# Two-layer graph network on one core: the second layer's first loads, its order check and its last chunk rearranged

### Which function is being tuned?

```python
h = relu(layernorm(x))
x = x + (relu(segment_sum((h * norm)[src], dst)) @ W.T + b)      # layer 0, norm = max(out-degree, 1) ** -0.5
h = relu(layernorm(x))
messages = segment_sum(h[src] @ W_msg.T + b_msg + edge_embed[type], dst)
gi, gh = messages @ W_ih.T + b_ih, h @ W_hh.T + b_hh             # layer 1, a GRU cell
r, z = sigmoid(gi_r + gh_r), sigmoid(gi_z + gh_z)
n = tanh(gi_n + r * gh_n)
x = x + (1 - z) * n + z * h
```

### What was edited?

It has five parts.

- The gates' weights are loaded by SP in the build, after chunk 23's own rows of types are moved (`c == CHUNKS - 2`), instead of at the head of layer 1.
- The turned rows of steps 0 and 1 (chunks 23 and 24) are copied from `hst` to `h1c` in SBUF; they are no longer written to HBM and read back. `h1c` lies in layer 0's table, so the copies wait for `used0`; and since `hst` is used again for chunk 24, ScalarE's write of it waits for the first copy.
- The destinations for the order check are loaded in layer 1 behind the turned rows of step 2 (`ORDER_AT`), and VectorE's check stands in its step 3 instead of ahead of step 1's adds.
- The last step's gates are split: the three matmuls on the old state stand ahead of the last part of the step's own product, the three on the messages behind it. The new state is made as z * old + (1 - z) * n, with the first product and 1 - z made before n is there (`last_state_vector`; they use `hst` and `aggr`).
- The last result goes out as two transfers, 112 rows by SP and 13 by ScalarE, both waiting for the result.

```diff
@@ -53,6 +53,8 @@
 
 KEY = 1025
 HSCALE = 4096.0
+
+ORDER_AT = 2
 PARTS = [(0, 13), (13, 26), (26, 38), (38, BLOCKS)]
 TBATCH = 10
 XP = 5
@@ -276,6 +278,8 @@
         hnew, at = carve(early, at, CH)
         h1c, at = carve(early, at, 2, CH)
 
+        old_part, new_share = hst[:, :], aggr[:, :]
+
         words = raw[:, :, :].rearrange("p g n -> p (g n)").bitcast(F32)
         wih_sb, whh_sb = words[:, 0:3 * D], words[:, 3 * D:6 * D]
         counted_n = work[:, 0:BLOCKS * CH // 2].bitcast(F16)
@@ -399,16 +403,22 @@
                 else:
                     sp.dma_start(ring[LO:128, par, 0:TB * CH], ring[LO:128, par, BLOCKS * CH:SLOTS * CH])\
                       .then_inc(sem("types_moved"), 16)
+                if c == CHUNKS - 2:
+                    sp.wait_ge(sem("fields"), CHUNKS)
+                    for to, a in ((wih_sb, wiht), (whh_sb, whht)):
+                        sp.dma_start(to, a).then_inc(sem("later_in"), 16)
             sp.wait_ge(sem("scaled"), 1)
             for k in range(TA):
                 sp.dma_start(tabv[1][LO + k:LO + k + 1, 0:TB, :, :], embh[TB * k:TB * (k + 1), :, :])\
                   .then_inc(sem("emb_in"), 16)
-            for k in range(CHUNKS - 2, CHUNKS):
-                sp.wait_ge(sem("hst"), k + 1)
-                sp.dma_start(h1T_d[k], hst[:, :]).then_inc(sem("h1T_out"), 16)
+
+            sp.wait_ge(sem("used0"), CHUNKS)
+            for m in range(2):
+                sp.wait_ge(sem("hst"), chunk(m) + 1)
+                sp.dma_start(h1c[:, m, :], hst[:, :]).then_inc(sem(f"h1c_in{m}"), 16)
 
         def sync_h1(sp, m):
-            sp.wait_ge(sem("h1T_out"), 16 * CHUNKS)
+            sp.wait_ge(sem("h1T_out"), 16 * (CHUNKS - 2))
             positive(sp, sem("hnew"), m - 1)
             sp.dma_start(h1c[:, m % 2, :], h1T_d[chunk(m)]).then_inc(sem(f"h1c_in{m % 2}"), 16)
 
@@ -417,15 +427,12 @@
             q = chunk(m)
             sp.dma_start(out_v[:, blocks(q), :], x_sb[P, blocks(q), :]).then_inc(sem("out"), 16)
 
+        def last_result(eng, rows):
+            eng.wait_ge(sem("result"), CHUNKS)
+            q = chunk(CHUNKS - 1)
+            eng.dma_start(out_v[rows, blocks(q), :], x_sb[rows, blocks(q), :]).then_inc(sem("out"), 16)
+
         def sync_layer1(sp):
-            sp.wait_ge(sem("fields"), CHUNKS)
-            for to, a in ((wih_sb, wiht), (whh_sb, whht)):
-                sp.dma_start(to, a).then_inc(sem("later_in"), 16)
-            sp.wait_ge(sem("used0"), CHUNKS)
-            halo = bass.AP(tensor=dst.tensor, offset=dst.offset, ap=[[PARTE, LO], [1, PARTE + 1]])
-            sp.dma_start(raw_dst[P, :], halo).then_inc(sem("dst_in"), 16)
-            sync_h1(sp, 0)
-            sync_h1(sp, 1)
             sp.wait_ge(sem("adj_out0"), 48 * 12)
             sp.wait_ge(sem("adj_out1"), 48 * 11)
             for m in range(2, CHUNKS):
@@ -435,11 +442,15 @@
                     sp.wait_ge(sem("added"), 4 * (m - 2) + j + 1)
                     sp.dma_start(ring[:, s, a * CH:b * CH], adj_d[q, :, a * CH:b * CH]).then_inc(sem(f"load{s}_{j}"), 16)
                 sync_h1(sp, m)
+                if m == ORDER_AT:
+                    halo = bass.AP(tensor=dst.tensor, offset=dst.offset, ap=[[PARTE, LO], [1, PARTE + 1]])
+                    sp.dma_start(raw_dst[P, :], halo).then_inc(sem("dst_in"), 16)
                 if m >= 4:
                     sync_result(sp, m - 4)
-            for m in range(CHUNKS - 4, CHUNKS):
+            for m in range(CHUNKS - 4, CHUNKS - 1):
                 sync_result(sp, m)
             sp.wait_ge(sem("emb_in"), 16 * TA)
+            last_result(sp, slice(0, 112))
 
 
 
@@ -835,6 +846,18 @@
             ch.wait()
             v.tensor_tensor(hnew, nn, hnew, ALU.add).then_inc(sem("hnew"), 1)
 
+        def last_state_vector(v, ch, m):
+
+            v.wait_ge(sem("z"), m + 1)
+            positive(v, sem("psO"), m)
+            ch.did(v.tensor_tensor(old_part, rz[:, 1, :], h1c[:, m % 2, :], ALU.mult))
+            ch.did(v.tensor_scalar(new_share, rz[:, 1, :], -1.0, 1.0, ALU.mult, ALU.add))
+            ch.wait()
+            v.wait_ge(sem("nn"), m + 1)
+            ch.did(v.tensor_tensor(hnew, new_share, nn, ALU.mult))
+            ch.wait()
+            v.tensor_tensor(hnew, old_part, hnew, ALU.add).then_inc(sem("hnew"), 1)
+
         def post1_out_vector(v, m):
             q = chunk(m)
             v.wait_ge(sem("psO"), m + 1)
@@ -866,7 +889,6 @@
             post0_norm_vector(v, ch, last)
             for j in range(1, 4):
                 add_counts(v, 0, j)
-            check_sorted(v, ch)
             counted = 4
             for m in range(1, last):
 
@@ -880,6 +902,8 @@
                 post1_state_vector(v, ch, m - 1)
                 add_counts(v, *parts[3])
                 post1_out_vector(v, m - 1)
+                if m == ORDER_AT + 1:
+                    check_sorted(v, ch)
                 for part in parts[4:]:
                     add_counts(v, *part)
             v.wait_ge(sem("added"), 4 * CHUNKS)
@@ -893,7 +917,7 @@
             post1_gate_vector(v, ch, last)
             v.wait_ge(sem("flag_sum"), 1)
             v.tensor_scalar(flag_i[:, :], psFlag, 0.0, None, ALU.is_gt).then_inc(sem("flag_set"), 1)
-            post1_state_vector(v, ch, last)
+            last_state_vector(v, ch, last)
             post1_out_vector(v, last)
 
 
@@ -999,7 +1023,9 @@
         def post0_hst_scalar(act, k):
             act.wait_ge(sem("psT"), k + 1)
             positive(act, sem("psM"), k)
-            positive(act, sem("h1T_out"), 16 * k)
+            positive(act, sem("h1T_out"), 16 * min(k, CHUNKS - 2))
+            if k == CHUNKS - 1:
+                act.wait_ge(sem("h1c_in0"), 16)
             act.activation(hst[:, :], psT, ACT.Copy).then_inc(sem("hst"), 1)
 
         def post0_high_scalar(act, k):
@@ -1101,6 +1127,7 @@
             for m in range(CHUNKS):
                 post1_message_scalar(act, m)
                 post1_gate_scalar(act, m)
+            last_result(act, slice(112, LO))
 
 
 
@@ -1231,25 +1258,40 @@
                 if post:
                     post(pe, CHUNKS - 2)
 
-        def post1_gates_tensor(pe, m):
-            pe.wait_ge(sem("msg"), m + 1)
+        def post1_gates_waits(pe, m):
             positive(pe, sem("z"), m)
             positive(pe, sem("nin"), m)
             if m == 0:
                 pe.wait_ge(sem("later_in"), 48)
             pe.wait_ge(sem(f"h1c_in{m % 2}"), 16 * (m // 2 + 1))
+
+        def gate_weights(w, a):
+            return w[:, D * a:D * (a + 1)]
+
+        def post1_gates_tensor(pe, m):
+            pe.wait_ge(sem("msg"), m + 1)
+            post1_gates_waits(pe, m)
             h = h1c[:, m % 2, :]
-
-            def gate(a):
-                w = slice(D * a, D * (a + 1))
-                pe.matmul(psRZ[a], wih_sb[:, w], msgs, start=True, stop=False)
-                return pe.matmul(psRZ[a], whh_sb[:, w], h, start=False, stop=True)
-
-            gate(0).then_inc(sem("psR"), 1)
-            w = slice(2 * D, 3 * D)
-            pe.matmul(psN[:, 0, :], wih_sb[:, w], msgs, start=True, stop=True)
-            pe.matmul(psN[:, 1, :], whh_sb[:, w], h, start=True, stop=True).then_inc(sem("psN"), 1)
-            gate(1).then_inc(sem("psZ"), 1)
+            pe.matmul(psRZ[0], gate_weights(wih_sb, 0), msgs, start=True, stop=False)
+            pe.matmul(psRZ[0], gate_weights(whh_sb, 0), h, start=False, stop=True).then_inc(sem("psR"), 1)
+            pe.matmul(psN[:, 0, :], gate_weights(wih_sb, 2), msgs, start=True, stop=True)
+            pe.matmul(psN[:, 1, :], gate_weights(whh_sb, 2), h, start=True, stop=True).then_inc(sem("psN"), 1)
+            pe.matmul(psRZ[1], gate_weights(wih_sb, 1), msgs, start=True, stop=False)
+            pe.matmul(psRZ[1], gate_weights(whh_sb, 1), h, start=False, stop=True).then_inc(sem("psZ"), 1)
+
+        def last_gates_old_tensor(pe, m):
+
+            post1_gates_waits(pe, m)
+            h = h1c[:, m % 2, :]
+            pe.matmul(psRZ[0], gate_weights(whh_sb, 0), h, start=True, stop=False)
+            pe.matmul(psN[:, 1, :], gate_weights(whh_sb, 2), h, start=True, stop=True)
+            pe.matmul(psRZ[1], gate_weights(whh_sb, 1), h, start=True, stop=False)
+
+        def last_gates_new_tensor(pe, m):
+            pe.wait_ge(sem("msg"), m + 1)
+            pe.matmul(psRZ[0], gate_weights(wih_sb, 0), msgs, start=False, stop=True).then_inc(sem("psR"), 1)
+            pe.matmul(psN[:, 0, :], gate_weights(wih_sb, 2), msgs, start=True, stop=True).then_inc(sem("psN"), 1)
+            pe.matmul(psRZ[1], gate_weights(wih_sb, 1), msgs, start=False, stop=True).then_inc(sem("psZ"), 1)
 
         def post1_turn_tensor(pe, m):
             pe.wait_ge(sem("hnew"), m + 1)
@@ -1286,9 +1328,11 @@
                             LAST0[h](pe, CHUNKS - 1)
                     if m and j == 1:
                         post1_gates_tensor(pe, m - 1)
+                    if m == CHUNKS - 1 and j == 2:
+                        last_gates_old_tensor(pe, m)
```

(6 more changed lines are left out.)

### Where does the old version spend its time?

The page is one execution under the profiler, slowest core; times in us unless marked ns, Lnnn a source line. Parts: engine busy times, 40 slices in busy tenths (PEclk is TensorE's granted clock), DMA queues, the critical chain, the costliest instruction groups (busy, mean ns, idle before and its releaser), DMA issues.

```text
span 925.6 us, 21030 instructions
## 1 busy us (share of the span) xinstructions
PE 848.0 (92%) x8962; PEld 756.9 (82%) x8962; DVE 772.8 (83%) x1043; ACT 502.0 (54%) x924; POOL 98.0 (11%) x77
## 2 busy tenths in 40 slices
PE   2263999999999999999999999799999999999996
PEld 2252888899888898888898888688889889888985
DVE  6997999999999999999999972477666766766885
ACT  1579588888888888888888873111110111111011
POOL 6880203003030030000000000000000000000000
PEclk9855999999999999999999999899999999999999
DMA  4541434346443464433454300776677667667750
GB/s 108 118 158 54 165 146 172 150 195 246 157 171 152 161 236 194 163 146 151 178 215 180 148 13 13 203 288 225 238 288 262 231 257 291 235 236 289 261 207 18
DMA packets 38596, 169.42 MB, mean 183 GB/s; under 512 B 8140, under 2 KB 21651, under 8 KB 35552
## 3 DMA queue, kind: packets, MB, share of 16 engines
q1 hardware_dynamic: 32188, 160.25, 45.8%
q0 software_dynamic: 6000, 6.48, 2.9%
q10 hardware_dynamic: 308, 1.28, 0.5%
HBM read 87.93 MB, written 80.00 MB: 181 GB/s over the span
## 4 chain that ended last, share of the span: by engine, by line
PE 50%; DVE 31%; issue 6%; ACT 5%; POOL 4%; DMA 2%; SPq 0%; DVEq 0%; ACTq 0%; POOLq 0%
PE ps L1281 27%; DVE work L732 11%; DVE work L725 11%; PE ps L1155 9%; PE ps L1144 5%; DVE work L740 4%; POOL tab L483 3%; ACT ring L952 2%; PE ps L1245 2%; PE ps L1246 2%; DMA tab<-dst 1%; ACT tab L963 1%; PE ps L1251 1%; PE ps L1250 1%; DMA tab<-dst,row_i 1%
## 5 line engine op out<-in xcount | busy, mean ns | idle before, releaser
L1144 PE MATMUL ps<-work 128*128 128x106 f16 x3125 | 431.1, 216 | 47.2 <-ACT ring L952 28.9
L1155 PE MATMUL ps<-ring,tab 125*128 125x250 f16 x2500 | 416.8, 272 | 0.7 <-ACT ring L957 0.7
L952 ACT ACTIVATE ring<-ps 128x848 f16<-128x848 f32 x375 | 330.4, 884 | 76.2 <-PE ps L1144 69.6
L1144 PEld LDWEIGHTS ps<-work 128*128 128x128 f16 x3125 | 286.2, 101 | 70.9 <-ACT ring L952 32.7
L1281 PE MATMUL ps<-ring,tab 125*128 125x250 f16 (+1 forms) x2500 | 277.0, 270 | 0.0
L1281 PEld LDWEIGHTS ps<-ring,tab 125*128 125x128 f16 (+1 forms) x2500 | 242.7, 97 | 28.7 <-issue 0.3
L1155 PEld LDWEIGHTS ps<-ring,tab 125*128 125x128 f16 x2500 | 244.4, 98 | 25.1 <-ACT ring L957 0.9
L725 DVE TENSOR_TENSOR work<-iota_row,mch 128x3906 f16<-128x3906 f16 x100 | 223.5, 2235 | 0.9 <-PE ps L1144 0.4
L732 DVE TENSOR_TENSOR work<-iota_w,mch 128x1550 f16<-128x1550 f16 x200 | 188.3, 984 | 0.0
L813 DVE TENSOR_TENSOR work<-work,ring 125x3250 f16<-125x3250 f16 (+1 forms) x92 | 161.7, 1780 | 0.0
L1093 ACT ACTIVATE tab<-ps,bg 128x250 f32<-128x250 f32 x25 | 11.7, 470 | 154.5 <-PE ps L1246 154.5
(11 more groups left out here) (167 smaller groups left out, 594.7 us busy)
## 6 DMA issues: line engine op xcount, KB each, us to landing
adjacency<-ring SPq DMA_DIRECT2D x23, 2937.5 KB
ring<-adjacency SPq DMA_DIRECT2D x46, 812.5 KB, 6.4
ring<-adjacency SPq DMA_DIRECT2D x46, 750.0 KB, 8.9
adjacency<-ring SPq DMA_DIRECT2D x23, 183.1 KB
h_turned<-hst SPq DMA_DIRECT2D x25, 125.0 KB, 1.9
tab<-h_turned SPq DMA_DIRECT2D x25, 125.0 KB, 2.0
out<-x_sb SPq DMA_DIRECT2D x25, 125.0 KB
x_sb<-x SPq DMA_DIRECT2D x3, 560.0 KB
```

Of the source, the lines that this page charges most:

```text
L952: act.activation(to(x * 2 * u, 2, x), ps[:, s:s + 2, 0:x * SLOTS].rearrange("p b (x h) -> p h b x", h=SLOTS), ACT.Copy).then_inc(sem("evac ...
L1144: last = pe.matmul(ps[:, 2 * (u % 2) + i // BANKW, o:o + WCOLS], lohot[:, s, k, :], combo[:, s, k, :], start=True, stop=True)
L1155: mm = pe.matmul(psD[c % 2], tabv[0][P, h, s, :], adj[c % 2][P, h, :], start=i == 0, stop=i == 2 * BLOCKS - 1)
```

### How long did it take before?

| | us |
|---|---|
| median of 3 runs (lowest to highest) | 929.01 (928.29 to 930.55) |
| the profiled execution | 927.55 |
| its span, from the first to the last instruction | 925.6 |
| TensorE busy | 848.0 |
| VectorE busy | 772.8 |
| ScalarE busy | 502.0 |
| mean granted TensorE clock over the span | 0.965 |

### Did it help?

Run time went down by 1.0%.

| | before | changed |
|---|---|---|
| median of 4 runs, us (lowest to highest) | 929.52 (928.29 to 930.55) | 919.73 (918.72 to 920.79) |
| profiled execution, us | 927.55 | 920.79 |
| its span, us | 925.6 | 918.8 |
| mean granted TensorE clock | 0.965 | 0.984 |

The ratio is 0.9898, 95% interval 0.9886 to 0.9909: 9.5 us less, between 8.5 and 10.6. The forecast was 7.8 us less and 921.2 us, with a range from 919.2 to 924.0. The direction and the mechanism of the front end hold; the gain is 0.7 to 2.8 us larger than the sum, and where that lies stays open. The mean clocks in the table do not explain it: among the runs of the kernel before they go from 0.962 to 0.996, and those of the changed kernel from 0.965 to 0.984.

What follows compares the result with a forecast made beforehand. TensorE's own work bounds layer 1's steady part, so only its two ends could gain: -8.03 + 0.2 = -7.8 us, from 929.01 to 921.2 us, range 919.2 to 924.0.

Steps and rivals of the forecast that it cites:

- front end: Start of layer 1: without waits, step 1's end to step 2 takes 7.91 instead of 15.94 us, -8.03 us.
- the sum: Whole kernel: -8.03 at layer 1's start and +0.2 at its end, together -7.8 us.
- a short wait for the new state: Layer 1's start: state late because the order check held VectorE until 595.76; counted within 3.16 us beside half-clock matmuls.
- SBUF copies, weights, loads of step 2: cost 0: Layer 1's start and the build: copies land in 1.9 us, weights and loads before they are needed; cost 0.
- Loads of step 3: cost 0 with 1.5 us to spare: Layer 1, step 3: behind the destinations, first load lands at 607.3, TensorE asks at 608.8; cost 0.
- the rival: Layer 1, step 3: destinations hold up its loads, a stall of 0.5 to 2.8 us, 921.7 to 924.0; chance 0.10.
- The order check in step 3: cost 0: VectorE in step 3: check costs 3.75 us, waits cover up to 3.3, state has 2.0 to spare; cost 0.
- The back end, +0.2: Last step: messages come 1.27 us later, chain behind them is 1.05 us shorter; +0.2 us.
- the forecast's own parenthesis on a cheap 1 - z: Last step: if 1 - z costs as good as nothing, the turn starts at 3.75 and the sum is -0.1 us.
- The split output, cost 0: Kernel's end: ScalarE's jump begins at about 921.5, ends at 923.9, ahead of TensorE's 925.3; cost 0, bounds 0 to +2.4.
- the second rival: Kernel's end: another sequencer ends last, four jumps holding each other up by 2.4 us, 923.6; chance 0.06.
- The signs: Right: no idle before gates, clock 1.00 to the end, TensorE's sequencer last; wrong: last drain by ScalarE or SP.

Runs made afterwards that it cites:

- the split step: The kernel before with the last step's gates and state alone split: 929.14 us beside 928.79, ratio 1.0003.
- the split output: The kernel before with the last result alone sent as 112 rows by SP and 13 by ScalarE: 928.15 us beside 927.97, ratio 1.0001.
- The third round: Beside 927.97 us: kernel before, order check moved, destinations cut, 919.91; changed kernel, destinations cut, one SP output, 920.33; the same with two SP outputs, 919.27.
- the two experiments on the order check: Order check alone moved in the kernel before: 919.61 us beside 928.79; order check alone put back to the seam in the changed kernel: 928.57 beside 928.79.

### Why was the prediction right, point by point?

- **The front end, -8.03 us.** Right in mechanism and place: gates without a wait, full clock, step 2 after 7.91 us. By the two profiles it is 8.19; the 0.16 us more is the end of the second part, which rows 4 put at 587.42 and the gates, without a wait, at 17.64 us behind layer 1, 587.26. Wrong in one point: it was read as the price of the waits, while it is the price in one execution. With the same front end the profiles of before, of the split step and of the split output have 33.74, 35.72 and 32.04 us from layer 1 to step 2, with waits of 4.87, 6.86 and 3.2 us for the turned rows; in the eight profiles without the destinations at the seam it is 25.54 or 25.55. So the price was 8.19, 10.17 and 6.49 us. That the sum was made from the middle one of them was luck: the mean is 8.3, but either of the others would have moved it by 1.7 to 2 us.
- **The gain beyond the sum: open.** The result has 9.5 us (8.5 to 10.6), and the order check moved alone, which measures this term without the rest, 9.8 (8.5 to 11.1). The third round, with three kernels of the changed kernel's time, has 8.5, 8.2 and 8.9, with intervals from 6.6 to 10.4. The stall of the profiled execution does not explain the difference, since its price lies within 0.1 us of the mean of the three. That execution, at 927.55 one of the faster ones (24 beside the first experiments: median 928.79, 927.08 to 931.12), won its time elsewhere: it came to layer 1 at 569.62, the earliest of fourteen profiles (569.62 to 571.44, the latest the changed kernel's). Three profiles of a stall that scatters by 3.7 us are too few for its mean; so the surplus of 0.4 to 2.0 us over 7.8 stays without a shown cause. The forecast of 921.2 was 1.5 us above the measured median, which lies 0.5 us inside the range's lower end.
- **Two waits behind one.** The prediction named the second one "a short wait for the new state", and counted it rightly into the 8.03 by comparing whole stretches. Listed by itself it would have been mis-sized: with the first wait gone and the check in place it is 6.84 us. That the comparison went from stretch to stretch, not from wait to wait, saved the sum.
- **SBUF copies, weights, loads of step 2: cost 0.** Right; the copies took 2.1 and 3.5 us. Their worth was not asked in the prediction; beside the moved check it is 0 as well, as the two experiments on the order check show. The copies were not tried alone.
- **Loads of step 3: cost 0 with 1.5 us to spare.** Right in cost, wrong in margin. I had taken the shortest landing of rows 8, 13.3 us, for the first load, with weights in front of it; behind one such transfer it is 14.4 to 14.7 us in three profiles. At 0.2 us to spare (0.2 to 0.4 in the three) the rival was much nearer than its chance of 0.10 said, and doubling the transfer showed what it costs beyond that.
- **The order check in step 3: cost 0.** Right: in that step VectorE's 3.75 us fit into its waits, and step 3 to 4 shows no wait of TensorE.
- **The back end, +0.2.** -1.38 + 1.27 = -0.1; the term that was off is the pair z * old and 1 - z, taken at 0.85 and measured at 0.59 us, as the forecast's own parenthesis on a cheap 1 - z had it.
- **The split output, cost 0.** Right in time. Wrong in order: ScalarE was to end 1.4 us ahead of TensorE and ended 0.7 behind it. Its branch came 2.8 us behind the turn's start (912.90 to 915.7) and not 2.1, in part because the turn ran at the low clock, and TensorE's jump was shorter. Which sequencer is last changed, as the second rival had it, without a price above what these runs can tell. TensorE's jump took 4.88 and 3.98 us in the two kernels' profiles, and from 3.48 (the weights in the build alone) to 5.40 (the check moved alone) in all fourteen; this scatter of 1.9 us is larger than any of the end's terms:

```profile
L1602 PEldq COMPARE_BRANCH  x1: 5403/5403/5403, 912.2 to 912.2; - x1
```

What makes a jump longer or shorter was not tried.
- **The signs.** Of those that were to show it right, two did not come: the clock did not stay at 1.00 to the end (0.77 from 912 to 913), and TensorE's sequencer was not last. A last drain by ScalarE was even named as a sign of being wrong. Both touch only the end, where no experiment found a difference that can be told.

### What carries over to other kernels?

Ask of a stall not only what ended it but what else would have ended it a moment later: two waits behind one slow transfer vanish only together, and four of the five parts here brought nothing that could be told without the fifth, though one of them alone had measured 2.8 us. Before moving a transfer out of the way, look at how its rows are shared out among the DMA engines; cutting 125 rows into 112 and 13 brought most of the gain without moving anything. Ask of a low clock on which work it falls: where another engine is the later one anyway, it costs nothing. And size a term from several executions when its cause is a transfer: the part of the time that TensorE's work sets repeats to a hundredth of a microsecond, the part that a landing sets scattered by over 3, and a fast execution need not have been fast in the stretch that you read.

### What did the runs show that I had not expected?

- A single 125-row transfer of 806 KB holds up the loads queued behind it by about 10.4 us (loads landed 14.7 us after their issue behind one, 25.1 behind two), and 8.1 us of the 14.7 go when it is cut in 112 and 13 rows.
- TensorE's granted clock fell to half, 1.2 GHz, after an idle time of only 2.24 us with the destinations cut at the seam, and stayed there for some 3 us. It fell behind the idle time (595.85 to 598.09) and not in it: 1.00 from 598 to 599, 0.73 from 599 to 600. The length of the idle time alone does not decide it. Ahead of the last turn TensorE idles 2.13 us in the changed kernel and 2.25 in the kernel before; in the one the clock is 0.77 from 912 to 913 and the turn takes 0.79 us, in the other it stays at 1.00 until 922, 2 us behind the turn, which takes 0.48.
- The jump over a path that is not taken costs TensorE's sequencer 3.48 to 5.40 us at the very end of the kernel. In the profile of before it is 4.88 us, more than the 3.1 us from the last output's issue (920.3) to SP's last branch behind its landing (923.4).
